# First batch of a state-space and expert block: token products in the up banks, other order on four engines

### Which function is being tuned?

```python
xn = _layernorm(x, axis=-1)
s = _L0_attn_ref(xn, L0_attn_W_in, L0_attn_conv_w, L0_attn_A_log, L0_attn_dt_bias, L0_attn_W_out)
g = _silu(_L0_ffn_ref(xn, L0_ffn_centroids, L0_ffn_expert_biases, L0_ffn_Ws_up, L0_ffn_Ws_down, L0_ffn_W_up, L0_ffn_W_down))
x = x + s * g

def _L0_attn_ref(x, W_in, conv_w, A_log, dt_bias, W_out):
    proj = jnp.einsum('btd,pd->btp', x, W_in)         # z, x_conv, B, C, dt
    ...
    xc = jax.nn.silu(...)                             # causal convolution, 4 taps, 256 channels
    A = -jnp.exp(A_log)
    dt = jnp.clip(jax.nn.softplus(dt_raw + dt_bias), 0.0001, 0.5)
    y = _ssd_chunked(xh, A, Bm, Cm, dt).reshape(Bsz, T, D_INNER)
    y = y * jax.lax.rsqrt(jnp.mean(y * y, axis=-1, keepdims=True) + eps)
    y = y * jax.nn.silu(z)
    return jnp.einsum('bti,di->btd', y, W_out)

def _L0_ffn_ref(x, centroids, expert_biases, Ws_up, Ws_down, W_up, W_down):
    ...
    shared = jax.nn.silu(xf @ Ws_up) @ Ws_down
    aff = xf @ centroids.T                            # 64 experts
    biased = aff + expert_biases
    _, idx = jax.lax.top_k(biased, TOP_K)             # TOP_K = 8
    sel = jnp.take_along_axis(aff, idx, axis=1)
    w = jax.nn.sigmoid(sel)
    w = w / (jnp.sum(w, axis=-1, keepdims=True) + 1e-08)
    cw = jnp.zeros((T, E), dtype=x.dtype).at[jnp.arange(T)[:, None], idx].add(w)
    h = jax.nn.silu(jnp.einsum('td,edf->etf', xf, W_up))
    y = jnp.einsum('etf,efd->etd', h, W_down)
    routed = jnp.einsum('etd,te->td', y, cw)
    return (shared + routed).reshape(B, S, D)
```

### Which lines change?

All of it acts on batch 0. The token products are written to the four up banks instead of the ring, and the transposed routing weights to the down bank, so neither waits for a ring bank there. ScalarE copies B, dt and the affinities out of the banks and takes the two exponentials first; the four silus of z come after the convolution inputs have been copied. TensorE computes the convolution inputs and B and C (nine fp32r matmuls) before the transposes of the routing weights, and the cumulative sums and the first two decay products before the fourth up product. VectorE does five of the six convolution taps and the low part of the second weight quarter ahead of the first weighting. The high parts of quarters 1, 2 and 3 and the low parts of 1, 2 and 3 are made later, and quarter 2 lands in a buffer of its own instead of `xc`. TensorE also multiplies constants, nine times before its first transpose and eight times before it waits for the routing weights. In all batches the slot of the B and C product goes from 2 to 1.

```diff
--- before.py
+++ after.py
@@ -141,7 +141,7 @@
 
         prod = sb("prod", [P, DEPTH, T])
         gate_t = sb("gate_t", [P, T])
-        landing = sb("landing", [P, 2, NP // 4 * P])
+        landing = sb("landing", [P, 3, NP // 4 * P])
         x_res = sb("x_res", [P, J, D])
 
         bank = [ctx.enter_context(nc.psum_tensor(f"bank{i}", [P, 512], F32)) for i in range(8)]
@@ -169,7 +169,7 @@
 
 
 
-        SLOT = {"conv": [1, 1], "bc": [2], "cum": [2], "between": [2, 3, 4, 4], "xct": [7, 10, 14, 19],
+        SLOT = {"conv": [1, 1], "bc": [1], "cum": [2], "between": [2, 3, 4, 4], "xct": [7, 10, 14, 19],
                 "score": [7, 10, 14, 19], "y": [12, 15, 19, 22], "delta": [12, 15, 19], "ygt": [17, 19, 22, 25],
                 "outp": [19, 22, 24, 30], "xnt": [15], "tok": [19, 20, 20, 21], "cwt": [29]}
 
@@ -195,6 +195,14 @@
 
         def bank_of(name, k=0):
             return bank[RING_BANK[place[name, k] % RING]]
+
+        def tok_bank(b, j):
+
+            return bank[U_BANK[j]] if first(b) else bank_of("tok", j)
+
+        def cwt_bank(b):
+
+            return bank[Y_BANK] if first(b) else bank_of("cwt")
 
         def wait_bank(pe, b, name, k=0, alone=False):
 
@@ -288,7 +296,9 @@
 
         CONSTANTS = 10
 
-        LAST_UP_LOW = 8
+        UP_HIGHS_LATER, UP_LOWS_LATER = [4, 6], [6, 9]
+
+        WARM, KEEP_WARM = 9, 8
 
         def merge(*parts):
 
@@ -312,10 +322,6 @@
                 while self.slot <= p:
                     self.slot = next(self.steps, LAST + 1)
 
-        def run(steps):
-            for _ in steps:
-                pass
-
         LAST = 10 ** 5
 
         def after(signal_, eng, b, k):
@@ -348,7 +354,7 @@
 
 
         land = [prod[:, 0:2, :].rearrange("p a t -> p (a t)"), landing[:, 0, :],
-                xc[:, :, :].rearrange("p g t -> p (g t)"), landing[:, 1, :]]
+                landing[:, 1, :], landing[:, 2, :]]
         land_proj = mix[:, :, :, :].rearrange("p a h t -> p (a h t)")[:, 0:WP]
         land_su = gate_t[:, 0:F]
 
@@ -566,16 +572,19 @@
                 yield SLOT["xnt"][0] + 1
                 filled["xnt"].wait(act, b)
                 act.activation(at(xh, b), bank_of("xnt")[:, :], ACT.Copy).then_inc(xh_ready.sem, 1)
+                def gate_of(j):
+                    if not first(b):
+                        yg_ready.wait_previous(act, b - 1, j)
+                    act.activation(half(sz, b)[:, j, :], tok_bank(b, j)[:, 0:DI], ACT.Silu).then_inc(sz_ready.sem, 1)
+
                 for j in range(J):
                     yield SLOT["tok"][j] + 1
                     filled["tok"].wait(act, b, j)
-                    ps = bank_of("tok", j)
                     if not first(b):
-                        yg_ready.wait_previous(act, b - 1, j)
-                    act.activation(half(sz, b)[:, j, :], ps[:, 0:DI], ACT.Silu).then_inc(sz_ready.sem, 1)
+                        gate_of(j)
                     route_step.wait_previous(act, b)
                     filled["delta"].wait_previous(act, b)
-                    act.activation(btd[:, j, :], ps[:, DI:TOK], ACT.Copy).then_inc(btd_ready.sem, 1)
+                    act.activation(btd[:, j, :], tok_bank(b, j)[:, DI:TOK], ACT.Copy).then_inc(btd_ready.sem, 1)
                 yield WHEN["dt_exp"][0]
 
                 dt_step.wait(act, b, 1)
@@ -583,10 +592,14 @@
                 btd_ready.wait(act, b)
                 route_step.wait_previous(act, b)
                 act.activation(sig[:, :, :], btd[:, :, N + H:], ACT.Exp, scale=-1.0).then_inc(affexp_ready.sem, 1)
+                yield SLOT["cwt"][0]
+                if first(b):
+                    for j in range(J):
+                        gate_of(j)
                 yield SLOT["cwt"][0] + 1
                 filled["cwt"].wait(act, b)
                 cw_stored.wait_previous(act, b)
-                act.activation(cws[:, :, :].rearrange("p k t -> p (k t)"), bank_of("cwt")[:, 0:J // 2 * P], ACT.Copy)\
+                act.activation(cws[:, :, :].rearrange("p k t -> p (k t)"), cwt_bank(b)[:, 0:J // 2 * P], ACT.Copy)\
                     .then_inc(cw_kept.sem, 1)
 
             def scan(b):
@@ -600,7 +613,7 @@
                     filled["xct"].wait_previous(act, b)
                     act.activation(xc[:, g, :], xraw[:, g, 0:T], ACT.Identity, scale=conv_sb[:, g, 0:1])\
                         .then_inc(tap0_done.sem, 1)
-                yield SLOT["bc"][0] + 1
+                yield SLOT["bc"][0] + 2
                 filled["bc"].wait(act, b)
                 filled["score"].wait_previous(act, b)
                 filled["y"].wait_previous(act, b)
@@ -687,16 +700,22 @@
             act.wait_ge(rows_landed, 16)
             act.activation(neg_a[:, :], rows_sb[:, E + 4:E + 8], ACT.Exp).then_inc(s_setup, 1)
             act.wait_ge(conv_landed, 16)
-            for n in (0, 1, 2):
-                split_high(n, SPLITS[n][0], SPLITS[n][1])
+            split_high(0, SPLITS[0][0], SPLITS[0][1])
             mixer.advance(WHEN["dt_exp"][0])
-            for n in (3,):
-                split_high(n, SPLITS[n][0], SPLITS[n][1])
+
+            def splits_left():
+                for n, slot in zip((2, 3), UP_HIGHS_LATER):
+                    yield slot
+                    split_high(n, SPLITS[n][0], SPLITS[n][1])
+
+            into = Mixer(merge(scan(0), enter(1), splits_left()))
+            into.advance(SLOT["conv"][1] + 1)
+            mixer.advance(SLOT["cwt"][0])
             mixer.advance(LAST)
-
+            into.advance(SLOT["bc"][0] + 2)
+            split_high(1, SPLITS[1][0], SPLITS[1][1])
             activate(0, 0)
-            act.wait_ge(s_split_lo, 2 + 3)
-            experts(0, Mixer(merge(scan(0), enter(1))))
+            experts(0, into)
             for b in range(1, NB - 1):
                 experts(b, Mixer(merge(scan(b), enter(b + 1))))
             experts(NB - 1, Mixer(scan(NB - 1)))
@@ -941,17 +960,19 @@
             dve.tensor_scalar(neg_a[:, :], neg_a[:, :], -1.0, None, ALU.mult).then_inc(s_setup, 1)
             dve.wait_ge(s_setup, 3)
             dve.wait_ge(conv_landed, 16)
-            for n in (0, 1, 2):
-                split_low(dve, n)
+            split_low(dve, 0)
             mixer.advance(LAST)
 
-            def split_left():
-                yield LAST_UP_LOW
-                split_low(dve, 3)
-
-            dve.wait_ge(s_split_lo, 2 + 1)
+            def splits_left():
+                for n, slot in zip((2, 3), UP_LOWS_LATER):
+                    yield slot
+                    split_low(dve, n)
+
+            into = Mixer(merge(scan(0), enter(1), splits_left()))
+            into.advance(WHEN["taps"][3])
+            split_low(dve, 1)
             weigh(0, 0)
-            experts(0, Mixer(merge(scan(0), enter(1), split_left())))
+            experts(0, into)
             for b in range(1, NB - 1):
                 experts(b, Mixer(merge(scan(b), enter(b + 1))))
             experts(NB - 1, Mixer(scan(NB - 1)))
@@ -984,15 +1005,17 @@
                     yield SLOT["tok"][j]
                     xh_ready.wait(pe, b)
                     xl_ready.wait(pe, b)
-                    wait_bank(pe, b, "tok", j, alone)
+                    if not first(b):
+                        wait_bank(pe, b, "tok", j)
                     t = slice(j * P, (j + 1) * P)
-                    mm3(bank_of("tok", j)[:, 0:TOK], at(xh, b)[:, t], at(xl, b)[:, t], wp_hi[:, 0:TOK], wp_lo[:, 0:TOK])\
+                    mm3(tok_bank(b, j)[:, 0:TOK], at(xh, b)[:, t], at(xl, b)[:, t], wp_hi[:, 0:TOK], wp_lo[:, 0:TOK])\
                         .then_inc(filled["tok"].sem, 1)
                 yield SLOT["cwt"][0]
-                wait_bank(pe, b, "cwt", 0, alone)
+                if not first(b):
+                    wait_bank(pe, b, "cwt", 0)
                 route_step.wait(pe, b)
                 for k in range(J // 2):
-                    last = pe.transpose(bank_of("cwt")[:, k * P:(k + 1) * P],
+                    last = pe.transpose(cwt_bank(b)[:, k * P:(k + 1) * P],
                                         sig[:, 2 * k:2 * k + 2, :].rearrange("p j e -> p (j e)"), ident[:, :])
                 last.then_inc(filled["cwt"].sem, 1)
 
@@ -1003,7 +1026,8 @@
                     c = slice(C_CONV + g * P, C_CONV + (g + 1) * P)
                     mm3(bank_of("conv", g)[:, :], wp_hi[:, c], wp_lo[:, c], at(xh, b), at(xl, b)).then_inc(filled["conv"].sem, 1)
                 yield SLOT["bc"][0]
-                wait_bank(pe, b, "bc", 0, alone)
+                if not first(b):
+                    wait_bank(pe, b, "bc", 0, alone)
                 c = slice(C_BC, C_BC + 2 * N)
                 mm3(bank_of("bc")[:, :], wp_hi[:, c], wp_lo[:, c], at(xh, b), at(xl, b)).then_inc(filled["bc"].sem, 1)
 
@@ -1102,6 +1126,9 @@
                     prod_ready.wait_previous(pe, b, p - len(U_BANK) + NQ)
                 else:
                     u_read.wait_previous(pe, b)
+                if b == 0 and p < J:
+                    sz_ready.wait(pe, b, p)
```

(19 more changed lines are left out.)

### Where does the old version spend its time?

One profiled execution on the slowest core, in us unless ns is written; L12 is line 12 of the kernel. 1 busy time (PEld: TensorE's weight loads), 2 busy tenths in 40 slices (PEclk: granted clock), 3 DMA queues, 4 the chain that ended last, 5 costly groups with the idle time before them and its releaser, 6 DMA issues.

```text
span 616.8 us, 8004 instructions
## 1 busy us (share of the span) xinstructions
PE 574.1 (93%) x2336; PEld 383.0 (62%) x2336; DVE 382.4 (62%) x919; ACT 300.1 (49%) x610; POOL 213.4 (35%) x278
## 2 busy tenths in 40 slices
PE   2389999999999999999999999999999999999996
PEld 2256775666755676656755677556666577566763
DVE  4547656666657738576576666677485774855542
ACT  4545363743637336463546526382364734455331
POOL 2224332444134520543315342245303452062330
PEclk9679999999999999999999999999999999999999
DMA  7253413543144341553225532434315532165210
GB/s 291 91 196 139 148 73 99 169 152 119 69 179 135 111 148 41 195 178 126 94 66 181 180 119 70 160 122 137 142 46 180 171 115 91 43 221 188 102 71 17
DMA packets 35116, 79.80 MB, mean 129 GB/s; under 512 B 3265, under 2 KB 17793, under 8 KB 34817
## 3 DMA queue, kind: packets, MB, share of 16 engines
q1 hardware_dynamic: 34416, 79.05, 37.4%
q10 hardware_dynamic: 656, 0.24, 0.2%
HBM read 76.13 MB, written 3.15 MB: 129 GB/s over the span
## 4 chain that ended last, share of the span: by engine, by line
PE 78%; ACT 8%; issue 6%; DVE 5%; DMA 2%; POOL 0%; POOLq 0%; SPq 0%; PEldq 0%; ACTq 0%; DVEq 0%
PE bank L1123 31%; PE bank L967 11%; PE bank L969 10%; PE bank L968 10%; PE bank L1070 5%; ACT bank L658 2%; PE bank L1054 2%; PE bank L1074 2%; DVE xc L831 2%; ACT L621 2%; ACT xraw L597 1%; PE bank L1079 1%; PE bank L1038 1%; PE bank L1033 1%; DVE prod L911 1%
## 5 line engine op out<-in xcount | busy, mean ns | idle before, releaser
L1123 PE MATMUL bank<-prod,dn 128*128 128x512 f32 x528 | 257.6, 593 | 0.0
L911 DVE TENSOR_TENSOR prod<-bank,cwb 128x512 f32<-128x512 f32 x256 | 171.1, 683 | 105.7 <-ACT bank L658 79.4
L658 ACT ACTIVATE bank<-bank 128x512 f32<-128x512 f32 x256 | 143.7, 582 | 60.5 <-PE bank L969 60.1
L967 PE MATMUL bank<-xl,up_hi 128*128 128x512 f32 (+1 forms) x264 | 151.5, 574 | 4.6 <-DVE prod L911 4.6
L1123 PEld LDWEIGHTS bank<-prod,dn 128*128 128x128 f32 x528 | 97.8, 189 | 56.1 <-issue 39.8
L969 PE MATMUL bank<-xh,up_hi 128*128 128x512 f32 (+1 forms) x264 | 105.3, 399 | 0.0
L968 PE MATMUL bank<-xh,up_lo 128*128 128x512 f32 (+1 forms) x264 | 104.9, 397 | 0.0
L489 POOL TENSOR_TENSOR mix<-decay,smask 128x512 f32<-128x512 f32 x32 | 42.0, 1314 | 141.9 <-DVE smask L848 141.9
L477 POOL TENSOR_TENSOR spread_hi<-upper,da_hi 128x512 fp32r<-128x512 f32 x32 | 39.2, 1226 | 134.0 <-DVE da_lo L773 105.4
L967 PEld LDWEIGHTS bank<-xl,up_hi 128*128 128x128 f32 (+1 forms) x264 | 50.3, 191 | 38.9 <-issue 26.2
L968 PEld LDWEIGHTS bank<-xh,up_lo 128*128 128x128 f32 (+1 forms) x264 | 50.4, 191 | 25.9 <-issue 22.8
(11 more groups left out here) (128 smaller groups left out, 704.3 us busy)
## 6 DMA issues: line engine op xcount, KB each, us to landing
cwb<-cw_rows SPq DMA_DIRECT2D x128, 512.0 KB, 4.3
x_tok<-x SPq DMA_DIRECT2D x8, 256.0 KB, 2.9
dn<-w_down SPq DMA_DIRECT2D x2, 1024.0 KB, 11.5
x_res<-x SPq DMA_DIRECT2D x8, 256.0 KB, 2.8
out<-S SPq DMA_DIRECT2D x8, 256.0 KB, 4.5
landing<-w_up SPq DMA_DIRECT2D x2, 512.0 KB, 9.1
cw_rows<-cws SPq DMA_DIRECT2D x16, 64.0 KB, 2.1
prod<-w_up SPq DMA_DIRECT2D x1, 512.0 KB, 6.4
```

The source lines that it names most:

```text
L658: act.activation(hid[:, :], hid[:, :], ACT.Silu).then_inc(u_read.sem, 1)
L911: dve.tensor_tensor(prod[:, p % DEPTH, :], bank[U_BANK[p % len(U_BANK)]][:, :], cwb[:, i % BLOCKS, p % 2, :], ALU.mult)\
L967: pe.matmul(out_, lhs_hi, rhs_lo, start=start, stop=False)
L1123: pe.matmul(bank[Y_BANK][:, :], dn[0:n, p, :], prod[0:n, p % DEPTH, :], start=(p == 0), stop=(p == NP)).then_inc(down_done.sem, 1)
```

### How long did it take before?

| | before |
|---|---|
| time, median of 3 | 618.69 us (618.69 to 619.79) |
| the profiled execution | 618.52 us, its span 616.8 us |
| TensorE matmul busy | 574.1 us, 93% of the span |
| VectorE busy | 382.4 us, 62% |
| ScalarE busy | 300.1 us, 49% |
| GpSimd busy | 213.4 us, 35% |
| chain that ended last, by engine | PE 78%, ACT 8%, issue 6%, DVE 5%, DMA 2% |
| TensorE busy, 0 to 20 us | 5.14 us |
| TensorE busy, 20 to 35 us | 6.15 us, granted clock 0.50, 0.65 and 0.69 in the three stretches of 5 us |
| TensorE busy, 35 to 40 us | 5.00 us, granted clock 0.63 |
| TensorE busy, 40 to 50 us | 9.02 us, granted clock 1.00 |
| TensorE busy, 100 to 170 us | 68.22 us, granted clock 1.00 |

### What was predicted before the run?

Until about 39 us a chain through ScalarE, token copies, VectorE routing and DRAM bounds the kernel, then TensorE at full clock. Gains of 1.2 + 3.3 + 0.9 = 5.4 us give 613.2 us, range 610.4 to 616.0.

### What happened to the run time?

Run time went down by 0.61%.

The changed kernel takes 615.0 us (median of 5, 614.8 to 615.18) against 618.69 us before; the ratio is 0.9939, 95% interval 0.9925 to 0.9954. That is 3.7 us faster where 5.4 us was forecast, inside the range of 610.4 to 616.0 us. The profiled execution took 615.0 us with a span of 613.3 us, 3.5 us shorter than the span before.

What follows compares the result with a forecast made beforehand.

Steps and rivals of the forecast that it cites:

- The moved work: TensorE: nine 512-column products, the sums and two decay products, about 14 pieces, move into idle time: 3.3 us less.
- a wait of 0.98 us that goes: TensorE, before the third decay product: the 0.98 us wait should mostly go, counted as 0.9 us in the sum.
- the half-clock stretch: TensorE, after the first weighting: should last about as long as before with other work in it; no gain counted.
- The first weighting: VectorE, after time steps, five taps and one low part: expected at about 31.2 us, 1.2 us earlier.
- The earlier routing: Two high parts and a table load leave ScalarE's chain: routing 2.5 to 3 us earlier, weights back about 29.7 us.
- The constant products: TensorE: they fall in idle time, and the clock is given no gain.
- The way to the other side: VectorE's GpSimd-slowed taps and leftover splits put first weighting near 36 us, holding the pairs: 620.5 us; chance of slower 0.02.

### Why was the prediction right in direction and range, and 1.8 us too good?

The main cause of the gain is the work of the state-space part that TensorE now does while it waits for the routing weights. Counted from the fourth up product to the first output product of the scan, TensorE needed 27.80 us before and 23.46 us after, 4.34 us less. With the scan's work put back behind the first weighting, and all else of the change kept, that stretch was 28.07 us and the kernel took 616.05 us; with the work moved and the first weighting in its old place on VectorE it was 23.55 us and the kernel took 611.75 us. What was lost again out of the 4.34 us is a restart of TensorE 0.93 us later than before. 4.34 less 0.93 is 3.41 us, and the profiled spans differ by 3.5 us.

By the median times the gain divides like this. With the scan's work left behind the first weighting the kernel was 2.5 us faster than before; with that work moved and the weighting ahead of the taps, another 4.3 us; with taps and low part in front of the weighting, as the change has it, 3.3 us slower again. So moved with its taps in front, the work brought only 1.05 us over the kernel that leaves it behind (615.0 against 616.05 us, with overlapping intervals).

**The moved work: right.** The prediction counted 14 products at 0.24 us and a wait of 0.98 us that goes, 4.2 us together. Measured were 4.34 us, and the wait is gone. New small waits are in that figure already: TensorE was busy for 4.83 us from 45 to 50 us and for 9.94 us from 50 to 60 us, so it stood still for 0.23 us there, and the waits gave 0.75 us and not 0.9. A little luck made up for it: the half-clock stretch, from which nothing was expected, was some 0.4 us shorter than before, worth about 0.2 us (an estimate, since a 512-column matmul takes 0.43 us in it and 0.23 behind it).

**The first weighting: wrong, this is the step that failed.** The prediction put it 1.2 us earlier than before, at 31.2 us; it came 1.03 us later, at 33.48. That term of the sum was wrong in size and in sign. It had the mechanism, namely that VectorE has to finish its time steps, five taps and a low part first, but three sizes were short. The taps began at 25.05 us and not at 24.3. They took 6.53 us and not 5.5 to 6. The low part took 2.06 us, where the sum left about 1.1. Together that is the whole 2.3 us between 31.2 and 33.48. The routing weights were not the reason: with the weighting ahead of taps and low part they let VectorE start at 30.34 us (29.7 had been counted on), and the kernel took 611.75 us, 3.3 us less than the changed kernel.

**Why the two were short.** VectorE and GpSimd slow each other. With GpSimd's spreads (the broadcasts that feed the decay products) held back until the taps were done, the five taps took 3.78 us and the low part 1.22 us. The other way round, a spread takes 1.04 us alone and 1.48 to 2.02 us beside taps or low part. The prediction had a row of the trace for the slowed taps, 4.04 us for three, but did not keep to it: at that rate five take 6.7 us, and it counted 5.5 to 6. The low part it charged at its undisturbed price, although the spreads go on for longer than the taps. The Trainium skill has this in "SBUF — State Buffer", section "Who interferes with whom": a VectorE instruction with two SBUF inputs contends with a GpSimd instruction that reads SBUF. The traces agree: taps and low part read two SBUF tensors, while a weighting, with one input in PSUM, took its 0.69 us beside a spread of 1.04 us where it came first.

**The earlier routing: smaller than forecast, and masked.** 2.5 to 3 us were expected for taking high parts and a table load out of ScalarE's way to the routing; routing started 1.87 us earlier and the weights left 1.94 us earlier. With ScalarE out of the way the token products on TensorE set the time. In the profiled execution of the changed kernel the four token products ran at half clock (0.32 us per matmul), so the last copy ended at 15.7 us. In another run with the same code up to there they ran at full clock (0.18 us per matmul) and routing began at 13.88 us. Even this gain only moved the start of VectorE's queue; with the scan's work left behind the weighting, and the rest of the change kept, the kernel was 2.5 us faster than before (ratio 0.9958, 0.9943 to 0.9973), so early routing is worth about that much where nothing masks it. How it divides among the token products in the up banks, the early exponentials, the later high parts and the constants was not measured.

**The constant products: right to give them nothing.** Without them the kernel took 615.12 us against 615.0. The half-clock stretch after the restart lasts 4.8 us with them (34.22 to about 39.06 us) and 5.3 us in the kernel before (33.29 to about 38.55 us), in both cases after TensorE had stood still for some time: 1.84 us with two decay products before it in the one, 4.62 us in the other. The profiled execution without them had 5.6 us (34.77 to about 40.4 us), but the median shows nothing of it.

**The way to the other side**, an end at 620.5 us with the first weighting near 36 us and the pairs behind it held up, had the mechanism that did occur, VectorE slowed by GpSimd, but not its size: the first weighting came at 33.5 us, and from TensorE's restart to the first output product TensorE stood still for no more than the 0.23 us above. The 620.5 us was not worked out from anything.

**The sum.** 1.2, 3.3 and 0.9 us make 5.4 us, which from 618.69 us gives 613.3 us and not 613.2. Of its terms the moved work and the wait came to 4.34 us for 4.2, and the first weighting, with TensorE's restart behind it, to 0.93 us lost for 1.2 won; the range was wide enough to hold that.

Open remain the shares of taps and low part in the 3.3 us, and whether the constants gain something where VectorE's queue masks nothing: there the kernel took 612.68 us without and 611.75 us with them, with overlapping intervals.

### What carries over to other kernels?

Work that is moved into one engine's idle time brings its helpers along: the products moved on TensorE were worth 4.3 us, but the taps and the low part put ahead on VectorE stood in front of the one instruction that everybody waited for and took 3.3 us back. Put the instruction that opens the next stage first in its engine's queue and let the rest follow; here the rest then fitted between the pairs for about 0.1 us. And where two engines slow each other, price every instruction that overlaps at the slowed rate that the trace shows, in full.

### What did the runs show of the hardware that was not expected?

Nine constant products ahead of the token products do not fix the clock at which those run. In five kernels with the same code up to there and the nine from 4.4 to about 8.6 us, two profiled executions had the twelve matmuls of the token products at full clock, 0.18 us apart, and three fell to half clock, 0.32 us apart, within the first five. Without the nine, three profiled executions had them at half clock from the first on (in the kernel before, all but the last product, which ran later, 0.17 to 0.26 us apart). The first two rows are TensorE's timeline of the kernel with the late spreads, the last two that of the changed kernel:

```profile
11.59 0.34 PE L992 MATMUL bank<-wp_hi,xh 128*128 128x388 f32 x1
11.77 0.34 PE L990 MATMUL bank<-wp_lo,xh 128*128 128x388 f32 x1
```

```profile
12.09 0.52 PE L990 MATMUL bank<-wp_hi,xh 128*128 128x388 f32 x1
12.41 0.53 PE L988 MATMUL bank<-wp_lo,xh 128*128 128x388 f32 x1
```

The granted clock of the stretch from 10 to 15 us was 1.00 in the first and 0.67 in the second. The Trainium skill, "TensorE: Matmul & The Clock Gate", section "What's actually happening", says that the same kernel can see a different number of cold matmuls from run to run; the traces agree with that. In the kernel before the stretch is recorded at 1.00 although its token products were 0.32 us apart there too, so early in the span the spacing of the matmuls is the surer sign.
